# Turning tiles within the latent products, and copying the turned columns earlier

**Profiler page.** One profiled execution on the slowest core, in us unless ns is written; L12 is line 12 of the kernel. 1 busy time (PEld: TensorE's weight loads), 2 busy tenths in 40 slices (PEclk: granted clock), 3 DMA queues, 4 the chain that ended last, 5 costly groups with the idle time before them and its releaser, 6 DMA issues.

```text
span 1510.6 us, 28701 instructions; the slowest of 8 cores (1506.6 to 1510.6 us)
## 1 busy us (share of the span) xinstructions
PE 1460.7 (97%) x8541; PEld 741.9 (49%) x8702; DVE 952.9 (63%) x1781; ACT 766.6 (51%) x1230; POOL 182.7 (12%) x402
## 2 busy tenths in 40 slices
PE   7899999999999999999999999999999999999998
PEld 5555544446666665444444444444444444444443
DVE  6855447556656642655767676676767668555566
ACT  4754326656666672324554555555554543444443
POOL 0000003224344341000000000000000011111110
PEclk9999999999999999999999999999999999999999
DMA  8961042002122225544777777777766656888774
GB/s 205 240 168 57 1 75 52 15 15 44 30 44 35 39 59 122 199 153 154 202 194 195 198 194 201 202 190 197 194 174 174 186 101 97 156 159 155 147 140 119
DMA packets 88452, 199.49 MB, mean 132 GB/s; under 512 B 40944, under 2 KB 40944, under 8 KB 83696
## 3 DMA queue, kind: packets, MB, share of 16 engines
q1 hardware_dynamic: 71024, 143.38, 34.3%
q0 software_dynamic: 17280, 54.27, 21.1%
HBM read 226.69 MB, written 25.17 MB: 167 GB/s over the span
## 4 chain that ended last, share of the span: by engine, by line
PE 87%; DVE 5%; issue 3%; DMA 2%; ACT 2%; DVEq 0%; POOL 0%; ACTq 0%; SPq 0%; POOLq 0%
PE ps_m__60 L1559 4%; PE ps_m__59 L1559 4%; PE ps_m__57 L1559 4%; PE ps_m__58 L1559 4%; PE ps_m__61 L1559 4%; PE ps_m__56 L1559 4%; PE ps_m__55 L1559 4%; PE ps_m__62 L1559 4%; PE ps_cx__42 L830 3%; PE ps_f__46 L742 3%; PE ps_m__59 L1647 2%; PE ps_m__60 L1647 2%; PE ps_m__58 L1647 2%; PE ps_m__61 L1647 2%; PE ps_m__62 L1647 2%
## 5 line engine op out<-in xcount | busy, mean ns | idle before, releaser
L1946 ACT ACTIVATE raw<-raw 128x512 bf16<-128x512 bf16 (+1 forms) x160 | 97.0, 662 | 72.2 <-DMA raw<-wd 72.2
L1474 POOL DMA_DIRECT2D raw<-wd x80 | 42.3, 529 | 740.9 <-ACT wc L1937 514.9
L518 POOL TENSOR_TENSOR p<-p,mask__2 128x64 bf16<-128x64 bf16 (+1 forms) x256 | 95.9, 379 | 151.2 <-ACT p L1315 147.8
L1970 ACT ACTIVATE gate<-c,sgate_c__8 128x512 bf16<-128x512 f32 x88 | 63.3, 719 | 87.4 <-DVE c L1830 59.7
L1708 DVE TENSOR_TENSOR wc<-b,wc 128x1024 bf16<-128x1024 bf16 x132 | 90.4, 685 | 10.3 <-ACT b L1937 7.6
L1937 ACT ACTIVATE wc<-stg 128x1024 bf16<-128x1024 int32 x88 | 92.1, 1046 | 0.2 <-DMA stg<-wu 0.2
L1937 ACT ACTIVATE b<-stg 128x1024 bf16<-128x1024 int32 x88 | 92.0, 1045 | 0.1
L830 PE MATMUL ps_cx__42<-v,p 128*128 128x129 bf16 x832 | 87.8, 220 | 0.6 <-POOL p L518 0.3
L830 PEld LDWEIGHTS ps_cx__42<-v,p 128*128 128x128 bf16 x832 | 61.2, 97 | 38.1 <-issue 9.6
L1315 ACT ACTIVATE p<-ps_s__43 128x512 bf16<-128x512 f32 (+3 forms) x128 | 61.7, 482 | 32.9 <-PE ps_s__43 L801 23.2
L1315 ACT ACTIVATE p<-ps_s__44 128x512 bf16<-128x512 f32 (+4 forms) x128 | 60.9, 476 | 33.6 <-PE ps_cx__47 L830 13.0
(11 more groups left out here) (520 smaller groups left out, 3042.7 us busy)
## 6 DMA issues: line engine op xcount, KB each, us to landing
stg<-wg SPq DMA_DIRECT2D x88, 512.0 KB, 7.8
stg<-wu SPq DMA_DIRECT2D x88, 512.0 KB, 7.8
raw<-wd POOLq DMA_DIRECT2D x48, 256.0 KB, 5.7
raw<-wd POOLq DMA_DIRECT2D x32, 320.0 KB, 5.4
x<-x_oth SPq DMA_DIRECT2D x8, 1024.0 KB, 11.7
x<-x_own SPq DMA_DIRECT2D x8, 1024.0 KB, 14.8
wo_sb<-w_o POOLq DMA_DIRECT2D x16, 512.0 KB, 5.4
x1t<-x_own SPq DMA_DIRECT2D x8, 1024.0 KB, 5.5
```

Of the source, the lines that this page charges most:

```text
L518: e.tensor_tensor(m.p[:, i % PRING, z0:a0 + 64], m.p[:, i % PRING, z0:a0 + 64], m.mask[:, 64 + z0 - a0:128], ALU.mult).then_inc(*pool.up(" ...
L1474: e.dma_start(out=both[:, 0:2 * (c1 - c0) * 128], in_=d.wd[n // NG, :, f0:f0 + 2 * (c1 - c0) * 128]).then_inc(*s.raw_in[k % (RAW // 2)].dm ...
L1946: a.activation(tile, tile, AF.Copy, bias=-128.0).then_inc(*act.up("down cast", k))
L1970: a.activation(m.gate[:, b, ta * 512:(ta + 1) * 512], c[:, :], AF.Silu, scale=m.sgate_c[:, i + b:i + b + 1]).then_inc(*act.up("silu", i, w ...
```

**Old kernel.**

| what | before |
|---|---|
| median of 3 runs | 1511.95 us |
| the profiled execution | 1512.2 us |
| its span on the slowest core | 1510.6 us (cores 1506.6 to 1510.6) |
| TensorE, VectorE, ScalarE busy over the span | 97%, 63%, 51% |
| TensorE busy in 20-40, 40-60, 60-80, 80-100 us | 14.95, 17.31, 15.03, 19.89 of 20 us |
| VectorE busy in the same stretches | 12.58, 17.43, 14.19, 12.14 of 20 us |
| granted clock in the same stretches | 1.00, 1.00, 0.90, 0.93 |
| DMA share in the same stretches | 0.94, 1.01, 0.98, 0.94 |
| waits of TensorE in the first 100 us, for normalised rows | 5.8 us in 3, longest 3.1 |
| the same, for the second wait on the weights of the latent products | 1.2 us |

**Reference program.**

```python
h = layernorm(x)                          # rows of 2048
kv = rmsnorm(h @ w_dkv, g_kv)             # latent rows of 512
k_pe = rope(h @ w_kr)                     # 64 rotated key columns
k_nope, v = kv @ w_uk, kv @ w_uv          # 16 heads
q = rope_part(rmsnorm(h @ w_dq, g_q) @ w_uq)
x = x + softmax(causal(q @ k)) @ v @ w_o
x = x + ffn(layernorm(x))
```

**Patch.** On TensorE, the transposes of tile n+1 move from behind the latent products of tile n into them, ahead of the thirteenth of the sixteen (n from 2 to 8). On VectorE, the copy of the turned columns of tile n-1 moves between the second and the third of the four statistics of tile n (n from 3 to 9), and the scaling of latent rows moves ahead of the shift. On ScalarE, the copy moves ahead of the root. The rows of tiles 2 and 3 are fetched right behind those of 0 and 1, the gains `g_kv` behind them, and the third and fourth part of the weights wait for the rows of tile 1.

```diff
     rows(0)
     rows(1)
-    e.dma_start(out=m.gkv[:, :], in_=d.g_kv_b).then_inc(*s.gkv_in.dma("g kv"))
     for n in range(2, NT):
-        if n == 3:
-            e.wait_ge(*s.wkvr_in[2].at("kvr"))
-        elif 4 <= n < 8:
+        if 4 <= n < 8:
             e.wait_ge(*s.act.at("h", n - 4))
...
         rows(n)
+        if n == 3:
+            e.dma_start(out=m.gkv[:, :], in_=d.g_kv_b).then_inc(*s.gkv_in.dma("g kv"))
...
         if i == 1:
             e.wait_ge(*s.x_in[x_slot(0)].at(0))
+        elif i == 2:
+            e.wait_ge(*s.x_in[x_slot(1)].at(1))
...
         for c in range(16):
+            if c == 12 and n <= 8:
+                turn(n + 1)
             i = t.matmul(kv_bank(m, n)[:, :], m.hT[n % 2][:, c, :], m.wkvr[:, c, 0:KVL], start=(c == 0), stop=(c == 15))
...
     for n in range(2, 8):
         project_kv(n)
-        turn(n + 1)
         project_rest(n)
         turn_kv(n - 2)
     for n in range(8, NT):
-        if n + 1 < NT:
+        if 8 < n < NT - 1:
             turn(n + 1)
-        turn_kv(n - 1 if n > 8 else 6)
+        if n > 8:
+            turn_kv(n - 1)
         project_kv(n)
         if n == 8:
-            turn_kv(n - 1)
+            turn_kv(6)
+            turn_kv(7)
...
         for j in range(4):
+            if 3 <= n < 10 and j == 2:
+                turned_last(n - 1)
             v.bn_stats(st[:, 6 * j:6 * j + 6], m.x[x_slot(n)][:, j * 512:(j + 1) * 512]).then_inc(*dve.up("stats", n, j))
...
     stats(3)
-    turned_last(2)
     shift(3)
...
     for n in range(2, 8):
-        turned_last(n + 1)
+        kv_rows(n - 1)
         shift(n + 2)
-        kv_rows(n - 1)
         rotate_key(n - 1)
...
     for n in range(8, NT):
-        if n + 1 < NT:
+        if 8 < n < NT - 1:
             turned_last(n + 1)
         if n == 8:
             kv_rows(n - 1)
             rotate_key(n - 1)
+            turned_last(n + 1)
...
     for n in range(2, 8):
+        turned_first(n + 1)
         deviation(n + 2)
-        turned_first(n + 1)
         normalise(n + 2)
```

**After the run.** Run time went up by 0.61%.

The median went from 1511.95 us (1511.32 to 1512.60 in 5 runs) to 1521.76 us (1520.92 to 1523.01 in 5 runs). The ratio is 1.0061 with a 95% interval of 1.0050 to 1.0072; the medians lie 9.8 us apart.

What follows compares the result with a forecast made beforehand. The prediction took a ring from one tile's transposes to the next's as the bound, about 7.2 us a tile; 8.5 + 1.3 - 5.8 + 0.3, about 4.3 us, plus 2 for the clock, gave 1518 us, range 1512.5 to 1528.

Steps and rivals of the forecast that it cites:

- the ring: Tiles 2 to 9, one tile's transposes to the next's: about 7.2 us a tile instead of 5.78, some 8.5 over six.
- delay at tile 3's transposes (fetch and start): Start of the kernel: sooner rows of tile 3 push back the weights TensorE waits for, 1 to 1.5 us of delay.
- from tile 9's transposes to tile 8's key columns: TensorE at tile 8: 5.8 us back, as only four products follow tile 9's transposes, less 0.3 for tile 6's turn.
- lowered clock: TensorE's clock: waits of over 2 us in each tile may hold it down longer, 2 us added.
- what comes back: At tile 8: only four products, some 1.8 us, follow tile 9's transposes instead of 7.65 us, giving back nearly 6.
- the turn of tile 6's latent rows: On TensorE, now behind tile 8's last four products: costs 0.3 us.

**Why the prediction was right in direction and range, and which of its terms were mis-sized.**

**The main cause.** Copying the turned columns of a tile amid the statistics of the next one puts half of those statistics, the aggregation and the scaling into a ring from one tile's transposes to the next's. On core 4 the round takes 7.41 to 7.43 us in three of six, and 44.93 us for the six, where it took 5.74 on average before (34.43 us for six); on every core the six rounds took 10.5 to 11.7 us longer. The two engine lists that make this ring, put alone into the kernel before, gave 1.0065 of its time. With the copy behind all four statistics the round took 5.91 us, with the copy ahead of them 8.54. And the place of this copy alone is enough: with the fetch of before and every other move of the change left in, the kernel took 1.0045 of the time of before (1.0031 to 1.0060) with the copy amid the statistics, and 0.9989 (0.9977 to 1.0001) with the copy behind them, some 8.5 us less. Each pair of statistics that enters the ring shows as about its own length: 1.28 us for two, with 0.26 for the aggregation, make the step from 5.91 to 7.42; two more made 1.12.

VectorE was less busy in this stretch after the change, and yet it is what sets the pace, since its list holds two statistics that were ready behind a copy that wasn't: it idled 1.98 us ahead of one such copy. The Trainium skill, page "PSUM — Partial Sum Buffer", section "Engine vs sequencer instructions", says that the queues of ScalarE, VectorE and GpSimdE are strictly first in, first out. The trace agrees for VectorE: the statistics started at 54.64, only behind the copy at 54.03, though the first two of that tile's four had run ahead of the copy, on the same rows.

**The terms, one by one.** The rows are of core 4 in both kernels, from the timelines; the table's last column takes the same differences on all eight cores. First TensorE's rows before (transposes of tile 3, tile 9, key columns of tile 8, transposes of tile 10), then after:

```profile
42.16 1.06 PE L546 MATMUL ps_h__27<-iden__0,h 128*128 128x128 bf16 x16
...
76.59 1.87 PE L546 MATMUL ps_h__27<-iden__0,h 128*128 128x128 bf16 x16 [3.11 <-ACT h L1179]
...
82.90 0.63 PE L581 MATMUL ps_v__30<-wkvr,hT 128*128 128x64 bf16 x16
...
90.61 1.05 PE L546 MATMUL ps_h__27<-iden__0,h 128*128 128x128 bf16 x16 [1.87 <-DVE kvn L926]
```

```profile
45.45 1.05 PE L547 MATMUL ps_h__27<-iden__0,h 128*128 128x128 bf16 x16 [2.13 <-DVE st__16 L893]
...
90.38 1.05 PE L547 MATMUL ps_h__27<-iden__0,h 128*128 128x128 bf16 x16
...
93.57 0.38 PE L617 MATMUL ps_t__32<-iden__0,kvn 128*128 128x128 bf16 x4 [0.99 <-DVE hT L909]
...
93.85 0.63 PE L584 MATMUL ps_v__30<-wkvr,hT 128*128 128x64 bf16 x16
...
99.87 1.05 PE L547 MATMUL ps_h__27<-iden__0,h 128*128 128x128 bf16 x16 [0.19 <-DVE kvn L932]
```

| step | forecast | core 4 | eight cores, mean (range) |
|---|---|---|---|
| delay at tile 3's transposes (fetch and start) | +1 to 1.5 | 45.45 - 42.16 = +3.3 | +2.6 (-0.2 to +4.2) |
| six rounds of the ring | +8.5 | 44.93 - 34.43 = +10.5 | +10.8 (+10.5 to +11.7) |
| from tile 9's transposes to tile 8's key columns | -5.8 + 0.3 = -5.5 | 3.47 - 6.31 = -2.8 | -3.2 (-4.3 to -2.0) |
| from there to tile 10's transposes | none | 6.02 - 7.71 = -1.7 | -0.3 (-1.7 to +0.4) |
| lowered clock | +2 | within the terms above | within the terms above |
| sum | +6 | +9.3 at tile 10, +9.8 in the median | +9.9 at tile 10 (+8.5 to +11.6) |

The start, the ring and what comes back all missed the same way, by about 1.3, 2.3 and 2.3 us on the mean of the cores. The 2 us put on the clock, which hardly shows inside the ring, made up for part of that by luck, so that the forecast of 1518 us came out 3.8 us low.

*The ring.* The prediction said 7.2 us a tile, by adding five rows and an estimate for the aggregation and the handovers; the six rounds took 7.49 on average on core 4, and those of before were a little shorter than the one distance of 5.78 that it took. The mechanism held and the term was too small by 2 us.

*The fetch.* The prediction said that fetching the rows sooner barely helps, and put 1 to 1.5 us of delay on weights that come later for it. The rows of tile 3 did land sooner: the wait for them ended at 30.46 instead of 35.02. But the last quarter of the weights was ready at 34.55 instead of 32.37, 2.2 us later, behind a wait of 2.40. After that wait TensorE ran at the lower of its two clock levels (granted clock 0.51 from 34.90 to 38.40, 1.2 GHz), which stretched six products from 0.215 to about 0.43 us apart and the 16 key products behind them from 0.47 to 0.87 us, 1.7 us in all. The delay differs by core: on core 6 it was 1.1 us, as forecast, on core 4 it was 3.3. Putting the old fetch back into the kernel after the change lowered its ratio from 1.0061 to 1.0045, 2.4 us (the intervals overlap; tile 10's transposes came 3.0 us sooner on the mean of the cores). The Trainium skill, page "DMA: Bandwidth & Descriptors", section "Issuing engines are not separate DMA queues", says that transfers started by the scalar, sync or GpSimd engine run on the same 16 DMA engines and interleave. The trace fits that: rows (issued by SyncE) came 4.6 us sooner and weights (issued by GpSimd) 2.2 us later, at a DMA share of 1.01 from 20 to 30 us in both kernels. But the change also holds the third and fourth part of the weights back until the rows of tile 1 have landed. GpSimd issued three parts from 9.44 us on before, and the last two only from 16.73 after:

```profile
9.44 1.76 POOL L471 DMA_DIRECT2D wkvr<-w_kvr  x3 [7.11 <-DMA x<-x_oth]
```

```profile
16.73 1.06 POOL L472 DMA_DIRECT2D wkvr<-w_kvr  x2 [7.28 <-DMA x<-x_oth]
```

No run takes the sharing and the later issue apart. Nor did DMA stay full, as the prediction took it to be: the rows of tile 4 are fetched only once the last weights have landed (SyncE issued them at 34.48), and from 30 to 35 us the DMA share was 0.59, where it was 0.87 before.

*What comes back at tile 8.* The prediction let nearly 6 us come back, since only four products follow tile 9's transposes, and charged 0.3 us for the turn of tile 6's latent rows, which moves behind them. The four products did follow in 1.8 us. But on core 6, from which the 7.65 us of before was read, this stretch was long (on core 4 it took 6.2 us): in this step core 6 gained 4.3 us, core 4 only 2.8. And the turn of tile 6 cost 1.4 us (92.14 to 93.57), since the turn of tile 7, now right behind it, waits 0.99 us. The row above names VectorE's copy for that wait; in the kernel the turn waits for tile 7's scaling and rotation, which ended at 92.83, and for ScalarE to copy tile 6's turned rows out of the PSUM tensor that both turns use, which ended last, at 93.43:

```profile
93.17 0.26 ACT L1193 ACTIVATE kpe<-ps_t__32 64x128 bf16<-64x128 bf16 x1
```

*Tile 10.* The prediction had no term behind tile 8. On core 4 TensorE waited 1.87 us ahead of tile 10's transposes before and 0.19 after, which gave back 1.7 us; on the mean of the cores it was 0.3.

*The clock.* Waits of over 2 us in each tile were forecast to hold the clock down for 2 us more. On core 4 a lowered clock cost next to nothing inside the ring: from 69.2 to 71.9 us products ran at the lower level (granted clock 0.50), and the next transposes, at 75.55, still came 7.43 us after the last ones, since the wait shrank instead:

```profile
68.12 1.05 PE L547 MATMUL ps_h__27<-iden__0,h 128*128 128x128 bf16 x16 [2.39 <-ACT h L1184]
69.01 1.80 PE L578 MATMUL ps_v__30<-wkvr,hT 128*128 128x512 bf16 x4
...
75.55 1.05 PE L547 MATMUL ps_h__27<-iden__0,h 128*128 128x128 bf16 x16 [0.53 <-ACT h L1184]
```

The transposes themselves stand in the ring, and there it did cost. On core 6 those of tile 5 ran at the lower level, and that round took 8.60 us, where it took 7.81 on core 4 with transposes of 1.05:

```profile
58.38 1.84 PE L547 MATMUL ps_h__27<-iden__0,h 128*128 128x128 bf16 x16 [2.25 <-ACT h L1184]
```

**What stays open.** With the copy behind the statistics and the fetch of after, the pace was 5.91 us but the ratio was 1.0032 (1.0018 to 1.0046); with the old fetch as well it was 0.9989. So the new fetch costs about 6.5 us there by the two ratios, and 2.4 us with the ring in place. In the profiled executions of these two kernels (1513.22 and 1509.24 us) tile 10's transposes came 3.0 us later with the new fetch on the mean of the eight cores, behind waits of 1.7 to 3.3 us on six of them; on core 6 the rows of tile 10 were 3.0 us late for their statistics. Seven more executions with the new fetch took 1514.32 to 1521.14 us; what they lost beyond this isn't shown. The two smaller moves in the lists, the scaling ahead of the shift and ScalarE's copy ahead of the root, weren't tried one by one.

**What to carry to other kernels.**

Before moving an instruction in an engine's list, follow the chain from its releaser through whatever stands behind it in that list, back to the same releaser one tile later: if it closes, its length is a floor on the pace, however idle the engines are. Work that doesn't depend on the releaser (here the statistics of a later tile) belongs where the ring leaves the engine free, beside the 2.09 us of normalising, and not between a copy and the shift that the next tile waits for. When terms are taken from one core, look at a second: here the same stretch took 7.65 us on one and 6.2 on another, and the delay at the start was 1.1 us on one and 3.3 on another.

**What was not expected of the hardware.**

The pace of a ring is steady: on core 4 six rounds took 44.93 us with the transposes within the products and 44.90 with them behind the products, though TensorE waited some 1.4 us a round in the second case and about 2.2 in most rounds of the first. A product at the lowered clock cost nothing where TensorE had that much wait to give (2.39 us shrank to 0.53), and its full stretch where it hadn't (1.7 us behind the last weights) or where the transposes in the ring ran at it (0.8 us in a round on core 6). Waits of much the same length were followed by the lower clock in some places (2.40 us for the last weights, 2.39 ahead of the transposes at 68.12) and not in others (2.25 us ahead of those at 60.31 on core 4, though the same 2.25 us ahead of the same tile's on core 6 was).
